# First x set loaded from ScalarE's queue, and its normalization work placed at other entries

## The diff under test

The load of the first set (blocks 31 and 32, 64 KB) is issued by ScalarE as the first thing of its program, where SyncE issued it after the third piece. `SETS_AFTER` now holds the places of sets 1 and 2: after the fourth piece (it was after the fifth) and, as before, after the eighth. Sets 3 and 4 stay behind the same chunks. ScalarE's square of set 0 goes half an entry earlier and its high part of set 0 as well; VectorE's sum of the squares of set 0 goes from entry 1 to 0, its low part from entry 1 to 3. The sum of set 1 goes from entry 1 to 2, its squares' sum from 3 to 4, its high part half an entry later, its low part from 5 to 7; the low parts of sets 3 and 4 go one entry later.

```diff
-    SUM_AT = (None, 1, 4, 12, 30)
-    SQUARE_AT = (2, 7, 11, 29, 65)
-    SQUARES_AT = (1, 3, 7, 16, 33)
-    HIGH_AT = (6, 11, 24, 43, 79)
-    LOW_AT = (1, 5, 13, 21, 39)
+    SUM_AT = (None, 2, 4, 12, 30)
+    SQUARE_AT = (1, 7, 11, 29, 65)
+    SQUARES_AT = (0, 4, 7, 16, 33)
+    HIGH_AT = (5, 12, 24, 43, 79)
+    LOW_AT = (3, 7, 13, 22, 40)
...
-    SETS_AFTER = (2, 4, 7)
+    SETS_AFTER = (3, 7)
...
                 if at in SETS_AFTER:
-                    e = SETS_AFTER.index(at)
+                    e = SETS_AFTER.index(at) + 1
                     load_blocks(e)
...
                 if i in BLOCKS_AFTER:
-                    load_blocks(3 + BLOCKS_AFTER.index(i))
+                    load_blocks(len(SETS_AFTER) + 1 + BLOCKS_AFTER.index(i))
...
         @block.scalar
         def _(act):
+            b0, b1 = SETS[0]
+            first = bass.AP(x.tensor, (TAIL - 1 + (b0 - 1) * BC) * D, [[D, P], [BC * D, b1 - b0], [1, D]])
+            act.dma_start(xb[:, b0:b1], first).then_inc(xb_landed[0], 16)
             act.wait_ge(warm_ready, 1)
```

## What the kernel has to compute

```python
h = jnp.maximum(_layernorm(x, axis=-1), 0.0)          # x: 4096 x 64
support = h @ weight                                  # weight: 64 x 64
mask = (adj != 0).astype(support.dtype)
rank = jnp.cumsum(mask, axis=1)
deg = rank[:, -1:]
k = jnp.minimum(deg, float(MAX_NEIGH))
pos = rank - (deg - k)
w = mask * jnp.where(pos > 0, DECAY ** (k - pos), 0.0)
out = x + w @ support + bias
```

## Where the time went without the edit

| what | before |
|---|---|
| median of 3 runs (lowest, highest) | 226.53 us (226.2, 228.85) |
| profiled execution: time, span | 226.17 us, 224.1 us |
| mean granted clock of TensorE in it | 0.969 |
| busy: PE, DVE, ACT, POOL | 203.4, 183.9, 185.4, 32.9 us |
| weights by Exp (L375), 264 of 687 ns | 177.3 us |
| DMA: bytes, mean rate over the span | 70.73 MB, 316 GB/s |
| VectorE waits for the first x set (sum, L446) | 5.2 us, once |
| VectorE waits for the high part of the first set (low part, L459) | 2.2 us, once |
| TensorE's weight loads wait for `adj` | 0.6 us in two waits |

### One profiled run, no edit

One profiled execution on the slowest core, in us unless ns is written; L12 is line 12 of the kernel. 1 busy time (PEld: TensorE's weight loads), 2 busy tenths in 40 slices (PEclk: granted clock), 3 DMA queues, 4 the chain that ended last, 5 costly groups with the idle time before them and its releaser, 6 DMA issues.

```text
span 224.1 us, 4366 instructions
## 1 busy us (share of the span) xinstructions
PE 203.4 (91%) x1635; PEld 138.1 (62%) x1665; DVE 183.9 (82%) x298; ACT 185.4 (83%) x282; POOL 32.9 (15%) x69
## 2 busy tenths in 40 slices
PE   7473698899998999999999999999999999999985
PEld 2252465556675666676766667776666777665654
DVE  1265977999999999989977878799999999999533
ACT  2055568899999998999999787999999999999660
POOL 4002727007000592000000330000000000000000
PEclk9969559999999999999999999999999999999999
DMA  6999999999999999999989999799999999700002
GB/s 181 286 297 324 345 358 352 386 387 384 354 384 389 384 389 386 391 390 389 382 308 384 391 326 378 249 391 376 394 369 390 377 390 391 274 0 3 0 0 94
DMA packets 46499, 70.73 MB, mean 316 GB/s; under 512 B 9488, under 2 KB 41488, under 8 KB 46480
## 3 DMA queue, kind: packets, MB, share of 16 engines
q1 hardware_dynamic: 46336, 70.34, 89.6%
q10 hardware_dynamic: 144, 0.13, 0.2%
HBM read 69.42 MB, written 1.05 MB: 314 GB/s over the span
## 4 chain that ended last, share of the span: by engine, by line
DVE 46%; PE 32%; DMA 8%; ACT 6%; issue 4%; SPq 1%; POOL 1%; DVEq 1%; another core or an unknown queue 0%; POOLq 0%
DVE mask_t L442 22%; DVE mask_t L424 20%; PE acc_ps L572 10%; PE cnt_ps L558 10%; PE tr_ps L541 9%; DMA adj_sb<-in_adj 6%; ACT wts L375 5%; PE acc_ps L581 3%; DMA xb<-in_x 2%; SPq L241 1%; DVE stat L446 1%; ACT scratch L397 1%; DVEq L441 1%; DVE xb L450 1%; DVE mask_t L438 1%
## 5 line engine op out<-in xcount | busy, mean ns | idle before, releaser
L375 ACT ACTIVATE wts<-cnt_ps,offset 128x512 fp32r<-128x512 f32 x264 | 177.3, 687 | 27.4 <-PE cnt_ps L558 25.3
L572 PE MATMUL acc_ps<-wts,sp 128*128 128x512 f32 x264 | 104.9, 484 | 1.5 <-DVE mask_t L442 1.4
L442 DVE TENSOR_SCALAR mask_t<-wts 1x1024 bf16<-1x1024 int32 x122 | 84.5, 692 | 16.9 <-ACT wts L375 10.2
L558 PE MATMUL cnt_ps<-mask_t,cnt_rest 128*128 128x512 bf16 x221 | 86.0, 395 | 7.1 <-DVE mask_t L442 4.1
L424 DVE TENSOR_SCALAR mask_t<-tr_ps 128x1024 bf16<-128x1024 bf16 x128 | 86.3, 674 | 5.3 <-PE tr_ps L541 5.2
L541 PE MATMUL tr_ps<-ident_h,adj_sb 128*128 128x128 bf16 x1056 | 83.3, 224 | 3.5 <-DVE mask_t L424 2.7
L541 PEld LDWEIGHTS tr_ps<-ident_h,adj_sb 128*128 128x128 bf16 x1056 | 72.4, 101 | 20.3 <-DVE mask_t L424 3.1
L572 PEld LDWEIGHTS acc_ps<-wts,sp 128*128 128x128 f32 x264 | 50.5, 193 | 5.4 <-issue 0.9
L558 PEld LDWEIGHTS cnt_ps<-mask_t,cnt_rest 128*128 128x128 bf16 x248 | 24.3, 99 | 45.5 <-ACT wts L375 29.3
L362 POOL TENSOR_TENSOR x_sb<-x_sb,bias_sb 128x128 f32<-128x128 f32 x16 | 9.8, 647 | 44.4 <-DMA x_sb<-in_x 44.4
L317 POOL TENSOR_SCALAR stat<-stat 128x8 f32<-128x8 f32 (+2 forms) x5 | 1.8, 351 | 53.6 <-DVE stat L455 53.6
(11 more groups left out here) (41 smaller groups left out, 35.6 us busy)
## 6 DMA issues: line engine op xcount, KB each, us to landing
adj_sb<-in_adj SPq DMA_DIRECT2D x24, 2036.0 KB, 11.4
adj_sb<-in_adj SPq DMA_DIRECT2D x4, 2160.0 KB, 11.1
adj_sb<-in_adj SPq DMA_DIRECT2D x3, 1016.0 KB, 10.0
adj_sb<-in_adj SPq DMA_DIRECT2D x2, 1020.0 KB, 9.7
adj_sb<-in_adj SPq DMA_DIRECT2D x4, 508.0 KB, 6.2
adj_sb<-in_adj SPq DMA_DIRECT2D x2, 512.0 KB, 5.3
x_sb<-in_x SPq DMA_DIRECT2D x4, 256.0 KB, 11.1
out_x<-x_sb SPq DMA_DIRECT2D x3, 256.0 KB, 3.3
```

Source lines behind the costliest of these rows:

```text
L375: act.activation(wts[st][:, j % SLOTS[st], group(g)], cnt_ps[:, g], ACT.Exp, bias=offset[:, kind:kind + 1], scale=LN2).then_inc(wts_ready, 1)
L442: dve.tensor_scalar(dst, fields, CAP, 2.0 ** -23, ALU.min, ALU.mult).then_inc(carry_ready, 1)
L558: pe.matmul(cnt_ps[:, g], weights[0:counts.shape[0]], counts[:, group(g)], start=True, stop=True).then_inc(counted, 1)
L572: end = pe.matmul(acc_ps[:, 2 * st + g], sp[:, BLOCKS - n], wts[st][:, j % SLOTS[st], group(g)], start=n == 0, stop=True, skip_group_check ...
```

## A guess before measuring

DMA engines, full before 50 us, were taken to bound the kernel: a compute lead of perhaps 5 us becomes waiting at the 50 us chunk, leaving a few tenths. Forecast 226.1 us, between 224.0 and 227.9.

## Measured

Change in run time: +0.8%.

The changed kernel took 229.19 us (median, 227.5 to 232.17), the kernel before 226.5 us beside it (226.02 to 228.85): a ratio of 1.008, with a 95% interval of 1.005 to 1.0109. It is slower by 0.5 to 1.1%, where no difference was forecast. The ratio goes by the means of the fast executions, 228.75 and 226.94 us, which leaves out three of the changed kernel's twenty, near 232 us.

The account below looks back on a forecast made before the run.

Parts of the forecast that it names:

- an earlier first mask: VectorE's start: first x set there when the transposes end, so first mask moves from 9.42 us to about 6, some 3.4 earlier.
- The limit that it built on: 16 DMA engines full long before 50 us; the chunk issued at 37.28 us lands at about the same time whenever compute asks.
- VectorE's wait of 2.2 us for the low part of the first set: VectorE, early: this wait should shrink, as squares and scaling start earlier and the low part is taken two entries later.
- a few tenths left: End of the kernel: a gain of a few tenths of a us remains, from SyncE's shorter list of issues.
- the 18.79 us for four chunks: SyncE's queue: it needed 18.79 us to issue four chunks, read as the queue being backed up.
- So compute gets ahead by perhaps 5 us at 20 us: Compute side, first 20 us: earlier first mask and shorter low part wait together give a lead of perhaps 5 us.
- the lead becomes a longer wait there: At the chunk landing near 50 us: TensorE, already waiting 0.36 us, waits longer, and the pace behind it stays.
- The way to slower that the prediction named: Past 50 us: TensorE's granted clock lowered for 17 us loses 4.8 us, ending at 231.3; slower by over 2% 0.08.

## Looking back

### Why the prediction was wrong

The prediction said that an earlier first mask would bring nothing, because a chunk of `adj` that lands at 50 us holds all engines whenever they ask for it; it forecast 226.1 us and no difference. The kernel became 0.8% slower (median 229.19 us). The main cause is one piece of VectorE's side work, the low part of set 1 of x, which the change placed so late that TensorE waited 2.02 us for it.

The limit that it built on is there. It put the first mask some 3.4 us earlier, and it came 3.2 us earlier (6.22 us, not 9.42); VectorE's wait of 2.2 us for the low part of the first set went too. It said that such a lead would turn into a longer wait at 50 us with a few tenths left. With the load moved alone, all entries as before, the lead was 2.0 us at entry 9 and 1.2 at entry 18, TensorE waited 1.36 us for the chunk where it waited 0.36, and 0.3 us came through to the end (median 226.0 us). When from that kernel 512 KB of the loads ahead of the chunk were left out, it landed 2.1 us sooner, and 1.95 us came through. In the six traces with these loads in place the chunk was issued anywhere from 35.3 to 39.1 us and landed between 49.8 and 50.0 in all. One row was misread without harm: the 18.79 us for four chunks were not all spent issuing. The first of the four issues took 5.05 us and each of the others 0.5 to 0.6; between them SyncE waited for buffers to come free.

The step that failed is the one that carries the lead to that chunk: "So compute gets ahead by perhaps 5 us at 20 us", and then "the lead becomes a longer wait there". The lead was 3.5 us at 18.6 us, where the weights of entry 4 began, and 1.2 us at entry 5, after a wait of 3.52 us for a piece of `adj`. With the load moved alone it was still 1.5 us at entry 8; in the changed kernel it was 0.5 us there, and then none: the changed kernel reached the chunk 1.3 us behind before and did not wait for it at all. The prediction counted what the load and the entries of set 0 bring and gave the moved entries of the other sets no term, without a reason. They cost more than the lead. The low part of set 1 went from entry 5 to entry 7, and the first product that reads it belongs to entry 8. Behind a carry, a mask and another sum it ended at 33.56 us, where it had ended at 29.05; the products waited 2.02 us for it; the count behind them, and ScalarE's weights behind that, went from 0.5 us ahead of before to 1.3 us behind. That this is the main cause, two kernels show: with that low part put at entry 6 and all else of the change kept, the last weights began at 215.22 us, not 216.80, level with the kernel before; with it put at entry 7 in the kernel before and nothing else changed, they began 1.7 us late.

Why no later wait swallows this lag as it swallowed the lead: there was next to no slack at the chunk. In the kernel before, TensorE waited 0.36 us for it, until 50.08 us, but the count behind it needs a carry of VectorE as well, and that ended at 50.60 us, 0.05 before the count's weight load. The changed kernel waits for the carry at the same count. Both kernels, before and then after:

```profile
49.93 0.67 DVE L442 TENSOR_SCALAR mask_t<-wts 1x1024 bf16<-1x1024 int32 x1
...
50.65 0.09 PEld L558 LDWEIGHTS cnt_ps<-mask_t,cnt_rest 128*128 128x128 bf16 x1
```

```profile
51.93 0.10 PEld L561 LDWEIGHTS cnt_ps<-mask_t,cnt_rest 128*128 128x128 bf16 x1 [0.37 <-DVE mask_t L445]
```

So the lag was 1.28 us at entry 18 and 1.28 at entry 19, on either side of the chunk: not even the 0.36 us came off it. From 50 to 75 us ScalarE is busy 23.7 of 25 us, and the lag stays. The limit was one-sided, and the prediction used only the side that takes gains away. The other 0.3 us of the 1.6 appear between entries 24 and 25, and only in traces that have the low part of set 3 at entry 22 and not 21; that part was seen, not isolated.

VectorE's order is why one entry matters so much: the input of this low part, ScalarE's high part, was there at 29.31 us, and VectorE began it at 32.96, after what stood ahead. The page "PSUM — Partial Sum Buffer" of the Trainium skill states, under "Engine vs sequencer instructions", that the queues of ScalarE, VectorE and GpSimd are strictly first in, first out. The trace agrees.

The way to slower that the prediction named, a lowered clock past 50 us, did not happen there: the clock was granted in full from 37 to 195 us in the traces before and after. The longer low stretch earlier on (0.50 from 18 to 27 us) was there with the late low part mended too, where the end was level with before. So it did not make the difference. Where a low stretch falls can cost a single execution as much, though: in one execution of the changed kernel with the low parts of sets 1 and 3 both put an entry earlier, half clock stood over the six products of entry 8, they took 2.86 us in place of 1.73, and from there the weights ran 0.7 us behind those of the kernel before. What the clock does in the last 10 us adds to single executions, and how far it adds to the 0.8% stays open; the lag of 1.56 us at the last weights is 0.7% of 226 us by itself.

### What to carry to other kernels

Where side work is placed by hand at steps of a pipeline, give each piece a deadline, the first instruction that reads it, and check a change of every entry against it, not only of those that the change is about. A resource that is met just in time absorbs a lead but not a delay: the wait at that point is at most the slack against a delay, and another engine's work beside it can leave less (here 0.36 us of waiting and next to no slack). To compare two traces of one program, subtract the start of the n-th instruction of a steady engine; a lead or lag shows as a constant, and its steps name the place. Compare the clock at the step as well, since a trace is one execution.

### What the runs showed of the hardware

The DMA engines took longer over small packets than their bytes say: 512 KB of x, in rows of 256 bytes, held back the chunk behind them by 2.1 us, some 245 GB/s, where chunks of `adj` alone move at about 385. The load of 64 KB, issued first and from ScalarE's queue, landed 1.9 us after the issue; from SyncE's, behind three pieces, it took 5.5 us. What the place and what the queue did of this was not tried apart. The Trainium skill's page "Trainium Kernel Development and Optimization" states under "Key Constraints" that loads from all queues run on the same 16 DMA engines and interleave. The traces agree as far as they go: the small load came through beside the first pieces, and no piece landed more than 0.7 us sooner or later than before.

Executions of one kernel differ by 2 to 3 us. In one of them the trace shows the clock at the end as the reason: with only the load moved and all entries as before, the profiled execution took 228.63 us where the median was 226.0. In its trace the weights ran 0.3 us ahead of before to the last; then the clock fell to half, 9 us before the end, and the last sixteen multiplies took 3.51 us in place of 2.05:

```profile
195.00:217.60 22.60, 21.73 (x153) 13.99 (x151) 15.97 (x26) 19.05 (x30) 0.00 (x0) 1.00 0.00 1
217.60:226.60 9.00, 6.28 (x28) 5.90 (x27) 2.39 (x5) 0.00 (x0) 0.00 (x0) 0.50 0.16 58
```

What makes it fall there is not shown. TensorE had waited 0.56 us for a copy just before, but that wait (0.55 or 0.56 us) is in all seven traces, and the fall came anywhere from 217.0 to 224.6 us. Nor is it shown that the end of the span sets the other executions apart: of the same kernel one took 225.84 us at a mean clock of 0.967, another 227.78 us at 0.976. Below 1% of difference, the start of the last weights in the traces said more than a handful of times, as long as the clock at the steps was the same.
